# Last block's power, values, projection and gate four steps further ahead in each engine's order

## The diff under test

In body 4 (`k == BLOCKS`), whose jobs for the last block follow its third group, jobs are issued by `t + 4` instead of `t`: the last `attention_out` and projection at step 6 instead of 10, split 7, `tT` 8, gate 9, `wT` 11. The last group's `v_steps` stand at steps 1 to 4 instead of 4 to 7 (three steps, not four), its power at step 0 instead of 2. The FFN tiles, and everything of bodies before, stay at their steps.

```diff
@@ -65,6 +65,7 @@
 
 FFN_EARLY = 10
 TILE_LAG, Y_LAG = 2, 4
+LEAD = 4
 
 
 def build(nc, a):
@@ -351,10 +352,17 @@
             return group_at((24 * k + t) // 8 - 1)
 
 
+        LAST_SLOT = GROUPS * BLOCKS
+
         def v_steps(k, t):
 
             slot, u8 = divmod(24 * k + t, 8)
-            return [(b, g, u8 - 4) for b, g in group_at(slot - 1)] if u8 >= 4 else []
+            first = 4 - LEAD + 1 if slot == LAST_SLOT else 4
+            return [(b, g, u8 - first) for b, g in group_at(slot - 1)] if first <= u8 < first + 4 else []
+
+        def c_step(k, t):
+
+            return t + LEAD if k == BLOCKS and t < 20 else t
 
         def ffn_at(k, t):
 
@@ -384,7 +392,7 @@
             if runs(k - 1):
                 Cs = {10: [("pr0", c_proj, 0), ("pr1", c_proj, 1)], 12: [("tT0", c_tT, 0), ("tT1", c_tT, 2)],
                       13: [("gate", c_gate, 0)], 15: [("wT", c_wT, 1)]}
-                jobs += [(name, k - 1, sig, i) for name, sig, i in Cs.get(t, [])]
+                jobs += [(name, k - 1, sig, i) for name, sig, i in Cs.get(c_step(k, t), [])]
             return jobs
 
 
@@ -708,7 +716,7 @@
 
             def body(k, par):
                 for t in range(STEPS):
-                    if t == 15 and runs(k - 1):
+                    if c_step(k, t) == 15 and runs(k - 1):
                         sc.wait_ge(*c_dve.at(k - 1, C_D))
                         S.activation(gt[:], gd[:], ACT.Tanh, scale=0.5).then_inc(c_tanh.sem, 1)
                     d, f = ffn_at(k, t)
@@ -958,7 +966,7 @@
                         pool.wait_ge(w_scaled.sem, c + 1)
                         G.tensor_tensor(w1l0[:, cs], main, w1h0[:, cs], ALU.subtract)
                         G.tensor_tensor(w1l5[0:64, cs], rest, w1hR[0:64, cs], ALU.subtract).then_inc(w_ready.sem, 1)
-                    if t == 10 and runs(k - 1):
+                    if c_step(k, t) == 10 and runs(k - 1):
                         pool.wait_ge(*c_dve.at(k - 1, C_VAR))
                         G.tensor_tensor(crstd[:, 0:3], cvar[:, 0:3], negh[:, 0:3], ALU.pow).then_inc(c_rstd.sem, 1)
 
@@ -970,7 +978,7 @@
                                         ).then_inc(c_rstd.sem, 1)
                         pool.wait_ge(*c_rstd.at(k - 1, 2))
                         G.tensor_tensor(crstd2[:, 0:3], cvar2[:, 0:3], negh[:, 0:3], ALU.pow).then_inc(c_rstd.sem, 1)
-                    if t == 12 and runs(k - 1):
+                    if c_step(k, t) == 12 and runs(k - 1):
 
                         pool.wait_ge(*c_dve.at(k - 1, C_XN))
 
@@ -1324,21 +1332,23 @@
                         values(k, par)
                     if t == 18 and runs(k):
                         attention_out(k, 0)
-                    if t in (2, 10) and runs(k - 1):
-                        attention_out(k - 1, 1 + t // 10)
-                    if t == 14 and runs(k - 1):
+                    if t == 2 and runs(k - 1):
+                        attention_out(k - 1, 1)
+                    if c_step(k, t) == 10 and runs(k - 1):
+                        attention_out(k - 1, 2)
+                    if c_step(k, t) == 14 and runs(k - 1):
                         c_top(k - 1)
                     for part, when, at in ((softmax_max, 0, front_at), (softmax_power, 2, back_at),
                                            (softmax_quotient, 4, front_at), (softmax_sum, 6, front_at)):
-                        if t % 8 == when:
+                        if t % 8 == (0 if part is softmax_power and k == BLOCKS else when):
                             for b, g in at(k, t):
                                 part(b, g)
                     if runs(k - 1):
-                        if t == 10:
+                        if c_step(k, t) == 10:
                             c_residual(k - 1)
-                        if t == 11:
+                        if c_step(k, t) == 11:
                             c_split(k - 1, (par + 1) % 2)
-                        if t == 15:
+                        if c_step(k, t) == 15:
                             c_weights(k - 1)
 
             bodies(ve, body)
```

## The computation

```python
h = _L0_tok_ref(x, L0_tok_w)                     # pairs of tokens pooled by a two-way softmax
h = h + _L0_attn_ref(_layernorm(h), ...)         # 12 heads, quantised, integer softmax to powers of two
h = h + _L0_ffn_ref(_layernorm(h), ...)          # 16 experts, best 4 of each token
...
# in the attention
    attn = log_int_softmax(fq_act(attn, s_attn), s_attn)
    o = jnp.einsum('bhnm,bhmd->bhnd', attn, v)
    o = fq_act(o, s_a2)
    o = o @ fq_weight(w_proj, sw_proj).T + b_proj
    return fq_act(o, s_a3)
...
# in the FFN
    g = t @ gate_w.T + gate_b
    vals, idx = jax.lax.top_k(g, K)
    w = jax.nn.softmax(vals, axis=-1) / K
    h = _swiglu(jnp.einsum('th,ehf->tef', t, w1) + b1)
    y = jnp.einsum('tei,eih->teh', h, w2) + b2
    out = jnp.einsum('teh,te->th', y, full_w) * K
```

## The kernel as it stood

| | |
|---|---|
| time, median of 3 | 608.57 us (608.44 to 609.82) |
| profiled execution, its own time | 609.9 us |
| its span, slowest core | 608.0 us (the eight cores: 602.6 to 608.0) |
| TensorE busy | 459.6 us, 76% of the span |
| VectorE, ScalarE, GpSimd busy | 474.5, 338.5, 270.7 us |
| chain that ended last | TensorE 50%, VectorE 32% |
| TensorE busy in 480-500, 500-520, 520-540, 540-560 us | 20.00, 18.35, 13.15, 20.00 us |
| granted clock there | 1.00, 1.00, 0.83, 1.00 |

### Its profile

How to read it: one execution, slowest core, us unless ns; L and a number is a source line. 1 busy time by engine, 2 the same in 40 slices (tenths; PEclk the granted TensorE clock), 3 DMA queues, 4 the chain that set the end, 5 groups by cost and what they waited for, 6 DMA issues and landing times.

```text
span 608.0 us, 8209 instructions; the slowest of 8 cores (602.6 to 608.0 us)
## 1 busy us (share of the span) xinstructions
PE 459.6 (76%) x2688; PEld 296.2 (49%) x2688; DVE 474.5 (78%) x744; ACT 338.5 (56%) x668; POOL 270.7 (45%) x285
## 2 busy tenths in 40 slices
PE   1249145468523799999668999985989999599996
PEld 1124022134212356666445666653657766467775
DVE  5646997979998889999999799998959873654332
ACT  1048557576652777876536778763547544243441
POOL 1260873955635235546233235663252731515332
PEclk9995555555555789999778999997979999799999
DMA  6410631112200043221000441220024151015320
GB/s 149 110 41 2 194 103 52 53 52 56 86 0 0 3 118 51 54 46 35 13 1 8 99 85 53 53 39 1 0 68 98 44 100 28 0 49 144 89 53 20
DMA packets 24838, 34.24 MB, mean 56 GB/s; under 512 B 5914, under 2 KB 22234, under 8 KB 24666
## 3 DMA queue, kind: packets, MB, share of 16 engines
q1 hardware_dynamic: 23740, 33.46, 22.8%
q10 hardware_dynamic: 1056, 0.26, 0.2%
HBM read 32.42 MB, written 1.28 MB: 55 GB/s over the span
## 4 chain that ended last, share of the span: by engine, by line
PE 50%; DVE 32%; issue 6%; ACT 6%; DMA 3%; POOL 2%; ACTq 0%; DVEq 0%; SPq 0%; POOLq 0%
PE bank L611 23%; PE bank L640 13%; DVE q L1024 3%; DVE q L1190 3%; DVE ee L1171 3%; DVE rsum L1173 2%; DVE pf L1024 2%; PE bank L688 2%; PE bank L686 1%; ACT ee L815 1%; PE bank L671 1%; DVE th L1024 1%; PE bank L555 1%; DVE vt L1023 1%; DVE xq L1024 1%
## 5 line engine op out<-in xcount | busy, mean ns | idle before, releaser
L640 PE MATMUL bank<-w,uring 128*128 128x192 f32 x576 | 115.0, 339 | 0.0
L640 PEld LDWEIGHTS bank<-w,uring 128*128 128x128 f32 x576 | 102.0, 200 | 7.3 <-issue 2.1
L611 PE MATMUL bank<-tT,w1h 128*128 128x384 f16 x384 | 98.5, 340 | 1.5 <-ACT ai L829 1.5
L611 PE MATMUL bank<-tT,w1l 128*128 128x384 f16 x384 | 97.5, 337 | 0.0
L883 POOL TENSOR_TENSOR uring<-uring,lring 128x384 f32<-128x384 f32 x48 | 57.7, 1206 | 80.2 <-DVE uring L1296 48.6
L883 POOL TENSOR_TENSOR uring<-uring,wring 128x384 f32<-128x384 f32 x48 | 51.6, 1078 | 91.2 <-DVE uring L1296 89.1
L1024 DVE TENSOR_SCALAR lring<-lring 128x384 f32<-128x384 f32 x96 | 39.3, 410 | 55.5 <-ACT lring L793 55.5
L937 POOL TENSOR_SCALAR ee<-ee,rs 128x187 f32<-128x187 f32 x96 | 54.9, 590 | 58.1 <-DVE rs L1177 58.1
L793 ACT ACTIVATE lring<-bank,lift 128x384 f32<-128x384 f32 x96 | 55.8, 581 | 34.1 <-PE bank L611 33.4
L719 ACT ACTIVATE uring<-bank 128x384 f32<-128x384 f32 x96 | 47.0, 490 | 49.6 <-PE bank L611 49.3
L1296 DVE SCALAR_TENSOR_TENSOR uring<-uring,lring 128x384 f32<-128x384 f32 x96 | 68.1, 709 | 3.3
(11 more groups left out here) (191 smaller groups left out, 898.8 us busy)
## 6 DMA issues: line engine op xcount, KB each, us to landing
lring<-w_rows SPq DMA_DIRECT2D x96, 96.0 KB, 4.0
wring<-w_rows SPq DMA_DIRECT2D x96, 96.0 KB, 3.8
lring<-in_w SPq DMA_DIRECT2D x4, 768.0 KB, 5.0
uring<-in_w SPq DMA_DIRECT2D x4, 768.0 KB, 4.9
w<-in_w SPq DMA_DIRECT2D x1, 2304.0 KB, 9.8
x<-in_x SPq DMA_DIRECT2D x8, 192.0 KB
ee<-in_wqk SPq DMA_DIRECT2D x1, 960.0 KB, 7.6
out<-res SPq DMA_DIRECT2D x8, 96.0 KB
```

What stands on the lines that cost most here:

```text
L611: last = mm(ps[:, 0:COLS], w[:, col:col + 128], T[:, j, :], start=n == 0, stop=n == 4)
L640: last = mm(o, slot_cols(u[t3 % RING][:, :], s), w2[:, t3, :], start=False, stop=t3 == TILES - 1, skip_group_check=True)
```

## Timing with the edit

New time over old: 1.0106, so slower.

The change makes the kernel slower: 615.06 us (613.66 to 615.77), against 608.49 us (607.33 to 609.82) for the kernel before in the same series. The ratio is 1.0106, 95% interval 1.0092 to 1.0119, or 6.4 us. The prediction was 611.1 us, with a range up to 613.0. Ratios, and the differences in us given as "over before", leave out three executions at 646 to 653 us in which the cores of one die ran slower (two of the kernel before, one of the kernel with the filled wait); the medians in us further down include them.

What follows compares the result with a forecast made beforehand. The prediction took TensorE to bound body 4, idle only where it waits for the last block's chain. It summed 608.6 us plus waits of 1.4 (first transposes) and 1.1 (projection) to 611.1 us, range 608.2 to 613.0.

Steps and rivals of the forecast that it cites:

- the sum: Whole kernel: 608.6 us plus new waits of 1.4 and 1.1 us gives 611.1 us.
- the wait at the transposes: First transposes after step 1: TensorE waits about 1.4 us for the power, which ends at about 485.3.
- the one at the projection: Before the projection: about 1.1 us of wait left, as step 6's first five products cover only 0.8 of 1.9 us.
- everything else keeps its size: Rest of the kernel: nothing besides the two added waits, 1.4 and 1.1 us, changes in size.
- the moved wait: At `tT`: the 6.24 us wait, with the short one for `wT`, moves to about 505 to 515 us, not removed.
- its length, 4.6 us: Last group's power on VectorE: three operations take 4.6 us, at step 0 from GpSimd's scaling end at 480.6.
- The reason given for this wait: At the projection: values move three steps, projection four, so the whole step between them goes; about 1.1 us of wait.
- The direction: Whole kernel: slower than before, chance 0.60; within 0.3%, 0.27; faster by over 0.3%, 0.13.
- the main argument: Projection and `tT` move by the same four steps, two FFN steps still between, so the 6.24 us wait moves, not removed.
- earlier inputs: Last block's FFN, still starting at step 14: it never waited for inputs, so having them earlier earns nothing.
- The strongest case against the forecast: Projection to `tT`: less FFN work on VectorE and ScalarE shortens the chain or covers part of its wait; about 606.5 us.
- Its own sum: A third of the 6.24 us `tT` wait and the slower clock behind it pays both new waits, giving about 606.5 us.

## Looking back

### Why the prediction was wrong

**Main cause.** The last group's transposes of the powers (`softmax_power` is VectorE's work before them) stand at step 1, where TensorE arrives before the power is ready. It stands idle for 2.33 us (2.32 to 2.67 on the eight cores), and on all eight cores the granted clock then is at 1.2 GHz for a stretch (0.50 to 0.71 of full between 486 and 492 us on the slowest core), which costs 1.7 to 3.0 us more. A second wait, at the projection, costs 0.87 us. With the same change one step later the first wait was 0.88 us, the clock stayed at full, and the kernel took 610.73 us, only 0.22% over before (interval 0.08 to 0.37%), against 1.06% for the change. With the wait of the change filled with 14 spare products, and nothing else, it was 0.47% (0.29 to 0.64%) over before: the slower clock is a third of the 6.4 us in the trace's median core (2.2 us), nearly half on the two slowest cores (2.9 and 3.0 us), and over half by these times (0.59 of 1.06 points).

**The step that failed: the sum.** It had 1.4 us for the wait at the transposes and 1.1 for the one at the projection, and "everything else keeps its size". Three points, from start to start:

- Clock after the new wait: nothing predicted, 2.2 us in the median of the cores. The trace of before showed what idle time can bring, for it has 0.50 and 0.54 of the full clock behind the 6.24 us wait at `tT` (525 to 528 and 528 to 531 us); the prediction carried that along with the moved wait and did not ask the same of the new ones.
- Wait at the transposes: 2.50 us and not 1.4. The power starts when GpSimd's scaling ends, as foreseen (measured from TensorE's end of step 1 even 0.5 us earlier), but its length, 4.6 us, was taken from one core, on which GpSimd's multiplies had just ended when the power began; it was 6.1 us. At step 0 GpSimd works through two FFN multiplies that had queued behind its scaling. The power's operations take 2.12 and 3.17 us there, before 1.32 and 2.50, and the multiplies take 3.03 us for two, where one alone takes 1.00. With the power one step later the third operation ran beside GpSimd too, and took 1.42 us and not 0.74. The kernel before had the long times too, on cores 2 and 4 (2.12 and 3.17 us, a pair of GpSimd's multiplies running) and for the first operation alone on core 7, and the short ones on the five cores where the multiplies had ended. So the price stood in the trace of before, on cores that the prediction did not read. No kernel was run to try the overlap by itself; in every trace the long times of this power come with it, and the short ones without. The Trainium skill, GPSIMD Engine Reference, section 1 (Specifications), has GpSimd's path to SBUF shared with VectorE, with contention for VectorE instructions in a two-port mode or with two SBUF inputs; the trace agrees for the operation with two inputs (2.50 to 3.17 us).
- Projection: 0.87 us for 1.1, as the values move three steps and the projection four. The reason given for this wait held, and its size nearly.

In the median of the cores the terms come to 2.50 + 2.2 + 0.87 = 5.6 us of the measured 6.4 (interval 5.6 to 7.2). On the slowest core they are 2.50 + 2.96 + 0.87, with 0.34 us more between `tT` and `wT`, 6.7 us in all, which is what its trace is longer by from step 1 to the end. Between `tT` and `wT` (the transposed expert weights) the median core differs by 1.0 us more: 12.2 us before and 13.2 after, medians of the cores. There the clock is low again behind the 6.24 us, for longer or shorter from core to core: before 12.1 or 13.0, after 12.9 to 13.4. In the kernels with parts of the change the median is 12.6 to 13.1, and 12.7 in the one that moves the power alone and leaves this stretch as it was. Whether that is an effect of the change is left open.

**What held.** The direction, and the main argument: moving the projection and the transposes behind it by the same number of steps moves the wait between them and removes nothing. It was 6.24 us before and after, and 13.09 us from projection to `tT` on every core. With the values ahead and the projection, split, transposes and gate put back in place the kernel still took 614.12 us (0.81% over before, 0.60 to 1.01%), so these cost little and earn nothing. Nor did earlier inputs help the last block's FFN, which had never waited for them. The strongest case against the forecast, that less FFN work beside the chain from projection to `tT` would shorten it, was not seen: that chain takes 13.1 us in all six kernels. Its own sum did not come out either. It set a third of the 6.24 us, 2.1 us, and a third of the slower clock behind it against the two new waits and arrived at 606.5 us. That clock costs about 2 us on the core read: the products from 526.83 to 530.35 take 3.52 us, where the same products at full clock take 1.79 (531.74 to 533.53). A third of it is 0.7 us, which gives about 608.3.

The power at step 0 by itself does no harm: moved alone, with values and projection in their old places, it gave 609.66 us, 0.06% over before (interval -0.07 to 0.19%).

### What to carry to other kernels

Before a stage is moved ahead in TensorE's order, ask on which of its inputs it will then wait, and price the input's producer with what the other engines do at the new place, not at the old. To a wait of TensorE that is new, add the slower clock behind it: here 2.3 us of idle time cost up to 3.0 us more, while 0.9 us cost nothing more. If a wait lies between two stages, moving both by the same distance moves the wait; moving only one of them was not tried here. Read a duration that a forecast rests on from several cores: the power took 4.6 us on one core of the kernel before and 6.1 us on another.

### What the runs showed of the hardware

- At this length of wait the clock falls on one core and not on another. Behind 2.32 us of idle time core 1 kept 1.00 while core 3 of the same execution, behind the same 2.32 us, and core 6, behind 2.34 us, went to 0.50, core 6 for about 7 us; the work that followed took 28.24 us on core 1 and 31.21 us on the other two. With the change itself all eight cores fell, behind 2.32 to 2.67 us. Behind 0.88 to 1.46 us no core fell. The fall need not come within the wait: on core 2 of the change the clock was 1.00 until about 485.8 us, 1.5 us after TensorE had gone on at 484.24. The Trainium skill, TensorE: Matmul & The Clock Gate, Part 1, has the full clock released by activity and the slower one as the state when idle, and has the point at which the clock rises after a kernel's start shift from run to run. The trace agrees with the two levels (0.50 and 1.00); the shift that it shows is between cores of one execution.
- Spare products held the clock: 14 of them, 2.44 us, in the place of the idle time gave 1.00 throughout and took the kernel from 1.06% to 0.47% over before, though their results are thrown away.
- VectorE and GpSimd slow each other in both directions: VectorE's one-input operation on 2244 uint16 elements goes from 1.32 to 2.12 us, its two-input operation from 2.50 to 3.17 us, GpSimd's multiply of 384 elements from 1.00 to about 1.5 us (3.03 us for two), and to 3.24 or 3.25 us on all eight cores with the power one step later. There, on the slowest core, the multiply starts 0.79 us into VectorE's two-input operation and ends 0.87 us after it, so it fares as if it had waited for that operation to end. Taking turns would give such sizes; that is argued from these rows and was not tried.
